# Order and grain of the first loads of a fused attention and FFN layer

**Profiler page.** The page is one execution under the profiler, slowest core; times in us unless marked ns, Lnnn a source line. Parts: engine busy times, 40 slices in busy tenths (PEclk is TensorE's granted clock), DMA queues, the critical chain, the costliest instruction groups (busy, mean ns, idle before and its releaser), DMA issues.

```text
span 1507.6 us, 18011 instructions; the slowest of 8 cores (1503.5 to 1507.6 us)
## 1 busy us (share of the span) xinstructions
PE 1460.8 (97%) x6712; PEld 664.4 (44%) x6848; DVE 585.9 (39%) x626; ACT 439.1 (29%) x507; POOL 154.2 (10%) x219
## 2 busy tenths in 40 slices
PE   5799999999999999999999999999999999999997
PEld 2344444444444445444444444444444444444443
DVE  0234889888889445103013013013013023022057
ACT  0010888888889005410110110100100100100122
POOL 7000011000001100740100100100101001001000
PEclk9899999999999999999999999999999999999999
DMA  9960444111114940760750850940930921921513
GB/s 139 164 103 0 84 71 66 20 29 29 23 35 92 220 79 1 140 106 7 125 99 1 134 90 1 148 75 0 157 67 7 169 49 18 170 38 29 84 73 151
DMA packets 42389, 116.59 MB, mean 77 GB/s; under 512 B 4032, under 2 KB 16320, under 8 KB 41152
## 3 DMA queue, kind: packets, MB, share of 16 engines
q0 software_dynamic: 38128, 96.48, 40.3%
q1 hardware_dynamic: 4176, 18.94, 3.4%
HBM read 203.49 MB, written 8.39 MB: 141 GB/s over the span
## 4 chain that ended last, share of the span: by engine, by line
PE 90%; DVE 3%; DMA 2%; issue 2%; POOL 1%; ACT 1%; DVEq 0%; ACTq 0%; POOLq 0%
PE ps L320 26%; PE ps L304 26%; PE ps L191 8%; PE ps L256 7%; PE ps L206 7%; PE ps L230 6%; PE ps L291 4%; PE ps L148 3%; PE ps L152 3%; DMA wks<-wk 2%; DVE r L522 1%; DVE stt L489 1%; PE ps L215 1%; ACT P L345 1%; PE ps L267 0%
## 5 line engine op out<-in xcount | busy, mean ns | idle before, releaser
L320 PE MATMUL ps<-w1s,dg 128*128 128x512 bf16 x2007 | 442.0, 379 | 3.0 <-DVE r L522 0.5
L522 DVE TENSOR_TENSOR r<-r,ps 128x1024 f32<-128x1024 f32 x128 | 156.2, 1221 | 692.8 <-PE ps L320 681.6
L304 PE MATMUL ps<-x1T,w0s 128*128 128x512 bf16 x1757 | 386.1, 379 | 1.9
L320 PEld LDWEIGHTS ps<-w1s,dg 128*128 128x128 bf16 x2048 | 199.9, 98 | 244.0 <-issue 3.7
L345 ACT ACTIVATE P<-ps 128x1024 bf16<-128x1024 f32 x256 | 261.0, 1024 | 37.7 <-PE ps L206 32.3
L391 ACT ACTIVATE dg<-ps,b0fm 128x1024 bf16<-128x1024 f32 x56 | 62.3, 1113 | 711.6 <-PE ps L304 700.1
L304 PEld LDWEIGHTS ps<-x1T,w0s 128*128 128x128 bf16 x1792 | 175.3, 98 | 211.4
L206 PE MATMUL ps<-qr,kv 128*128 128x512 bf16 x510 | 151.7, 379 | 2.1 <-ACT P L345 1.8
L191 PE MATMUL ps<-xq,wqs 128*128 128x512 bf16 x512 | 149.8, 379 | 1.5
L230 PE MATMUL ps<-P,kv 128*128 128x512 bf16 x482 | 145.8, 379 | 0.8 <-ACT P L345 0.7
L206 PEld LDWEIGHTS ps<-qr,kv 128*128 128x128 bf16 x512 | 49.6, 98 | 64.1 <-issue 5.8
(11 more groups left out here) (60 smaller groups left out, 709.8 us busy)
## 6 DMA issues: line engine op xcount, KB each, us to landing
w0s<-w POOLq DMA_DIRECT2D x64, 512.0 KB, 14.3
w1s<-w POOLq DMA_DIRECT2D x64, 512.0 KB, 17.9
wqs<-wq POOLq DMA_DIRECT2D x16, 512.0 KB, 5.7
r<-xn SPq DMA_DIRECT2D x8, 1024.0 KB, 8.5
out<-r SPq DMA_DIRECT2D x16, 512.0 KB, 3.0
xo<-xT POOLq DMA_DIRECT2D x8, 512.0 KB, 57.7
woA<-wo POOLq DMA_DIRECT2D x16, 256.0 KB, 6.0
woB<-wo POOLq DMA_DIRECT2D x8, 512.0 KB, 18.7
```

What stands on the lines that cost most here:

```text
L304: mm = T.matmul(bank(2 * (c % 2) + hq), w0s[c][:, dc, :], x1T[:, dc, hq * B:(hq + 1) * B], start=dc == 0, stop=dc == DC - 1)
L320: mm = T.matmul(bank(4 + 2 * dh + nb), dg[c][:, t * 128:(t + 1) * 128], w1s[c][:, o:o + B], start=c == 0, stop=c == NCK - 1)
L522: DV.tensor_add(half, half, PT[2 + dh].ap()).then_inc(f2_add, 1)
```

**Timings so far.**

| | us |
|---|---|
| time, median of 3 runs | 1510.16 (1508.25 to 1535.27) |
| time of the profiled execution | 1509.09 |
| its span, slowest core (core 2) | 1507.6 |
| spans of the eight cores | 1503.5 to 1507.6 |
| PE busy | 1460.8 (97%) |
| DVE busy | 585.9 (39%) |
| ACT busy | 439.1 (29%) |
| PE waiting for first-block transfers (L148 behind wk), 6 times | 24.2 |

**Reference program.**

```python
Q = x @ W_q;  K = x @ W_k;  V = x @ W_v          # split into heads
Qr, Kr = rope(Q), rope(K)                        # cos/sin tables by position
weights = softmax(Qr @ Kr.T / sqrt(128))
x = layernorm(x + (weights @ V) @ W_o)
D = gelu(x @ W0.T + bias0)
x = layernorm(x + D @ W1.T + bias1)
```

**Modification.** The unit matrix, the bias and the two tables are issued by SyncE after the second piece of the second block's x has landed; before, the first two went out at once, and the tables after the fifth piece (chunks 6 and 7) of the first block. The first block's 16 chunks come in pieces of 1,1,1,1,2,2,2,2,2,1,1 chunks instead of 1,1,2,2,2,2,2,2,2, so there are 33 issues of GpSimd for it where there were 27.

```diff
-    CH0 = [(0, 1), (1, 1)] + [(i, 2) for i in range(2, DC, 2)]
+    CH0 = [(i, 1) for i in range(4)] + [(i, 2) for i in range(4, 14, 2)] + [(14, 1), (15, 1)]
...
     def sp(e):
         SY = nc.sync
+        e.wait_ge(d_x[0][1], 16)
         SY.dma_start(out=idn.ap(), in_=idnd).then_inc(d_id, 16)
         SY.dma_start(out=b0fm.ap(), in_=b0f).then_inc(d_b0, 16)
-        e.wait_ge(d_in0[4], 48)
         SY.dma_start(out=ct.ap(), in_=ctabd).then_inc(d_ct, 16)
         SY.dma_start(out=st_.ap(), in_=stabd).then_inc(d_ct, 16)
```

**Outcome.** New time over old: 0.9973, so close to no change.

| | before | after |
|---|---|---|
| time, median of 11 executions, us | 1510.16 | 1505.5 |
| ratio of the comparable executions | 1 | 0.9973, 95% interval 0.9963 to 0.9983 |
| profiled execution, us | 1509.09 | 1505.05 |
| its span, slowest core, us | 1507.6 (core 2) | 1503.5 (core 4) |
| spans of the eight cores, us | 1503.5 to 1507.6 | 1500.1 to 1503.5 |

The kernel is 4.1 us faster (0.27% of 1510; 2.6 to 5.6 by the interval). The executions in which a die ran at a lower clock are in the medians, which differ by 4.7 us, but not in the ratio.

The account below looks back on a forecast made before the run. The prediction took PE's wait for the first block's transfers, up to the last landing, as the bound. 5.8 + 1.7 = 7.5 us, less 0.5 to 1 us, gave about 7 us gained: 1503 us, range 1499 to 1507.

Parts of the forecast that it names:

- What bounds the stage: First block, first 55 us: PE waits for transfers, so the last chunk's landing and the work left then count.
- the tables' term: First block: moving the 1 MB of tables lets the last chunk land near 49.5 us instead of 55.35, gaining 5.8 us.
- I count nothing for the clock: First block: the idle 6.29 us and half clock after it should go, but transfers set the stage's end; no gain counted.
- Half the work behind the last landing: End of first block: one chunk instead of two left at the last landing, eight matmuls of 216 ns, 1.7 us less.
- No price for smaller pieces: First block: single chunks at the start only bring work forward; no cost was put down for smaller pieces.
- Given back, 0.5 to 1 us at the third block: Third block: its x still lands near 82 us while PE wants it near 80; 0.5 to 1 us taken off.
- The tables still come in time: Second block: tables land near 70 us, ahead of that block's end, so the rotation holds nothing up.

**Why the prediction was right in direction and too high in size.**

The prediction was 1503 us (1499 to 1507), about 7 us less than before. The kernel took 1505.5 us, and it is 4.1 us faster by the executions that compare.

The main cause of the 4.1 us: the first block waits for its transfers, and 1 MB of tables no longer goes through the DMA engines among them. With the loads moved alone the kernel was 2.7 us faster (1.4 to 4.1 by the interval); with the tables loaded twice in the old place it was 3.2 us slower (1.7 to 4.7). The unit matrix and the bias, 64 KB, were moved with the tables and not tried apart. The second cause is the single chunks at the end: added to the moved loads they brought another 2.0 us. The single chunks at the start seem to have taken some 0.6 us off again. These three are steps from one kernel to the next, so that their sum is 4.1 proves nothing; that the new pieces alone brought 1.4 us, and 1.4 + 2.7 = 4.1, does support it.

- **What bounds the stage: right.** The prediction said that PE (TensorE) waits for the first block's transfers and that the end of the stage follows the last landing. The first K matmuls of the second block came 4.08 us sooner on the slowest core, and the spans differ by 4.1; nothing was gained or lost behind that.
- **The step that failed most: the tables' term, 5.8 us; it measured 3.7.** The prediction took the landings of three early pieces of one core, 5.1 us apart, as the pace that would hold to the end, and put all that was missing down to the tables. The pace does not hold. With the loads moved and the old pieces, the slowest core took 22.4 us for the four pieces behind chunks 6 and 7 (29.12 to 51.51), 5.6 us each: 1.9 us more than at 5.1, with no tables under way. In the mean of the cores, taking the tables away moved the last landing by 3.7 us (53.4 to 49.7), and doubling them moved it by 3.8 the other way (one execution each).
- **"I count nothing for the clock": right for the whole change, but not with the loads moved alone.** The old idle time in the middle of the stage, with half clock behind it, cost nothing, as PE caught up before the last piece. But with the loads moved and the pieces in twos, PE idled 2.3 to 3.7 us just before the last piece and computed it at half clock on five cores; on the slowest that cost 1.36 us (7.27 instead of 5.91 us from landing to the second block). That part of the work is on the path. With all its new pieces, the whole change shows full clock there on every core; with only the last two chunks single, one core fell to half clock.
- **Half the work behind the last landing, 1.7 us: right.** It measured 1.73 us. The single chunks at the end brought 2.0 us, although the last chunk landed up to 1.2 us later with them. A likely reason is that half clock behind the last wait came on one core instead of five; no run shows the two apart.
- **No price for smaller pieces: the second step that failed.** The prediction put nothing down for it ("single chunks at the start only bring work forward"). With the loads moved, the new pieces let the last chunk land 1.8 us later in the mean of the cores (49.7 to 51.5, one execution each); why is open. For the chunks at the start the sign itself is in doubt. Left out, the kernel took 1505.08 us, against 1505.5 with them; with the first chunks single and the last in twos it took 1507.99 us, against 1506.87 with neither. The intervals overlap. With all sixteen chunks single it took 1506.91 us, so it is no fixed price for each issue: fifteen more cost 1.1 us of landing, where the six before had cost 1.8.
- **Given back, 0.5 to 1 us at the third block: did not happen there.** PE waited for no x of the third block. It waited 1.35 us for x of the second, but that wait covers one for ScalarE's copies of V, and for the load of 1.28 us ahead of them, by which ScalarE fetches its function table: 1.42 us of PE's time both before and after. That these 0.5 to 1 us were taken off for nothing brought the forecast nearer to the result by luck.
- **The tables still come in time: right.** VectorE had them at 72.9 us (forecast near 70), and the next keys came at 83.6.

So 5.8 + 1.7 less up to 1 us became, in the mean of the cores, 3.7 for the tables, less 1.8 for the smaller pieces, plus 1.7 for the half piece at the end: 3.6 us, which is what the mean of the spans gained in the profiled executions. On the slowest core it is 2.35 us of landing and 1.73 behind it.

**What to carry to other kernels.**

Where a stage waits for transfers, look for other loads in flight among them: here 1 MB issued by SyncE held up GpSimd's transfers by some 3.7 us. Move such a load behind the point where the compute becomes the limit, and price it by doubling it in place. Make the last piece small: what was left behind the last landing was on the path at full length, and here, with the loads moved alone, waits of 2.25 to 3.65 us before it were followed by half clock just there on five of eight cores. Look through all that stands between the last landing and the next stage: here ScalarE's load of its function table, 1.28 us, stayed in it. Take the pace of a queue from its end, over all cores, and not from a few early pieces of one.

**What the runs showed of the hardware.**

- The clock fell just behind short waits. With the loads moved alone, idle times of 2.25 to 3.65 us before the last piece were followed by half clock on five cores, and idle times of 2.46 to 2.97 us by full clock on the other three; so the length of one wait does not decide it.
- Neighbouring cores (0 and 1, 2 and 3, 4 and 5, 6 and 7) ended the first block 1.8 to 3.4 us apart before and 1.4 to 3.1 us apart after, and which of the two was ahead changed from run to run. The time is that of the slowest core, so gains in the mean of the cores (3.6 us in span, profiled executions) and on the slowest core (4.1) need not agree.
- ScalarE's load of its function table took 1.28 us in the kernel before and after, and stood behind the last V matmuls of the first block; before, PE then waited 0.61 us for the first copy.
